# A selective scan on 8 cores: where the input products are kept, when they are made, and which PSUM banks hold B and C

**Trace summary.** How to read it: one execution, slowest core, us unless ns; L and a number is a source line. 1 busy time by engine, 2 the same in 40 slices (tenths; PEclk the granted TensorE clock), 3 DMA queues, 4 the chain that set the end, 5 groups by cost and what they waited for, 6 DMA issues and landing times. The chain is left out here.

```text
span 190.4 us, 3086 instructions; the slowest of 8 cores (188.7 to 190.4 us)
## 1 busy us (share of the span) xinstructions
PE 165.9 (87%) x1168; PEld 80.3 (42%) x1168; DVE 144.7 (76%) x229; ACT 105.8 (56%) x193; POOL 84.9 (45%) x61
## 2 busy tenths in 40 slices
PE   0799999899999999999999999997667579999891
PEld 0343454122222224786457634454335346537440
DVE  0776898899988999758532289999999999953711
ACT  2001586698666698543255879995655646703220
POOL 1000039999995932003005500999667577500010
PEclk9999999999999999999999999999999999999998
DMA  5993000000000000000200013200000000000002
GB/s 147 264 295 114 3 0 5 0 0 5 0 0 3 0 0 0 3 0 5 72 40 0 5 26 84 55 0 0 0 3 0 0 0 0 0 0 3 0 0 55
DMA packets 2478, 5.67 MB, mean 30 GB/s; under 512 B 416, under 2 KB 672, under 8 KB 2464
## 3 DMA queue, kind: packets, MB, share of 16 engines
q1 hardware_dynamic: 2384, 5.35, 9.9%
q10 hardware_dynamic: 80, 0.13, 0.2%
HBM read 4.43 MB, written 0.26 MB: 25 GB/s over the span
## 5 line engine op out<-in xcount | busy, mean ns | idle before, releaser
L1738 POOL TENSOR_TENSOR hc<-hS,cs 128x1024 f32<-128x1024 f32 x15 | 35.3, 2368 | 21.0 <-ACT cs L1647 10.4
L705 POOL TENSOR_TENSOR uS<-eS,vS 128x1024 f32<-128x1024 f32 x14 | 27.1, 1971 | 25.7 <-DVE uS L999 25.7
L1729 DVE TENSOR_TENSOR_SCAN hS<-da,PS 128x1024 f32<-128x1024 f32 x16 | 36.6, 2286 | 1.8 <-ACT da L1640 0.4
L1647 ACT ACTIVATE cs<-PS 128x1024 f32<-128x1024 f32 x15 | 15.4, 1026 | 13.2 <-PE PS L1494 13.0
L1009 DVE TENSOR_TENSOR on<-PS,rden 128x1024 f32<-128x1024 f32 x16 | 19.4, 1214 | 2.1 <-PE PS L931 1.3
L1018 DVE STREAM_TRANSPOSE oT<-on 128x1024 f32<-128x1024 f32 x16 | 19.9, 1246 | 0.6
L1721 DVE TENSOR_TENSOR PS<-dtu,PS 128x1024 f32<-128x1024 f32 x16 | 19.3, 1209 | 0.3 <-PE PS L1476 0.3
L407 PE MATMUL PS<-sel 128*128 128x512 bf16 x69 | 18.7, 380 | 0.0
L1640 ACT ACTIVATE da<-dt,An 128x1024 f32<-128x1024 f32 x16 | 18.2, 1140 | 0.0
L797 ACT ACTIVATE uS<-uS 64x1024 f32<-64x1024 f32 x16 | 16.4, 1053 | 0.6
L931 PE MATMUL PS<-uS,taps 128*32 128x512 f32 x128 | 15.4, 598 | 1.0 <-POOL uS L705 0.7
(11 more groups left out here) (316 smaller groups left out, 265.7 us busy)
## 6 DMA issues: line engine op xcount, KB each, us to landing
x<-in_x SPq DMA_DIRECT2D x3, 512.0 KB, 6.4
x<-in_x SPq DMA_DIRECT2D x2, 256.0 KB, 8.1
cst<-in_consts SPq DMA_DIRECT2D x1, 512.0 KB, 10.2
rope<-in_rope SPq DMA_DIRECT2D x1, 512.0 KB, 3.2
pb<-in_pack_b SPq DMA_DIRECT2D x1, 414.0 KB, 9.4
taps<-in_band SPq DMA_DIRECT2D x1, 256.0 KB, 8.7
sel<-in_select SPq DMA_DIRECT2D x1, 256.0 KB, 10.2
stack<-xhi SPq DMA_DIRECT2D x4, 64.0 KB, 2.0
```

Source lines behind the costliest of these rows:

```text
L705: G.tensor_tensor(*weighted(k, hh), ALU.mult).then_inc(u_pool, 1)
L1729: V.tensor_tensor_scan(hS[:, n % RING, :], da[:, n % RING, :], banks(b_bank(n)), 0.0, ALU.mult, ALU.add).then_inc(scan_done, 1)
L1738: G.tensor_tensor(hc[:, n % HC_RING, :], hS[:, n % RING, :], cs[:, n % CS_RING, :], ALU.mult).then_inc(hc_done, 1)
```

**Starting point.**

- median of 3 runs: 192.01 us (191.94 to 193.97)
- the profiled execution: 192.21 us
- its span on the slowest core: 190.4 us (cores 188.7 to 190.4)
- granted TensorE clock, by core: 0.995 to 1.0
- busy: PE / DVE / ACT / POOL: 87% / 76% / 56% / 45%
- the 16 scans, first start to last start: 111.2 to 164.1 us
- the 16 products, first start to last start: 109.6 to 162.8 us

**Reference program.**

```python
x_dbl = einsum('bld,ed->ble', xi, x_proj_w)
dt = softplus(einsum('blr,dr->bld', x_dbl[..., :1], dt_proj_w) + dt_proj_b)
Bm = x_dbl[..., 1:17]
Cm = x_dbl[..., 17:]
A = -exp(A_log)
def step(h, inp):
    dt_t, B_t, C_t, u_t = inp
    dA = exp(dt_t[:, :, None] * A)
    h = dA * h + dt_t[:, :, None] * B_t[:, None, :] * u_t[:, :, None]
    y = einsum('bdn,bn->bd', h, C_t)
    return (h, y)
...
y = ys + D * xi
y = y * silu(z)
return einsum('ble,de->bld', y, out_proj_w)
```

**Change tried.** The products are written to `bu`, a ring of three tiles in SBUF, and the scan reads them there. From state 3 on VectorE makes the product of state n+1 before the scan of state n. B keeps two pairs of banks for states 0 to 3 and has one pair from state 4 on, freed by the product that read it; C alternates between two pairs. In TensorE's loop the selection of C and the sum over states come one round later than before (`c_select(n)` and `y_sum(n-2)` where it was `c_select(n+1)` and `y_sum(n-1)`), the selection of B for state 4 comes before the loop, and the transpose back comes in round 15. ScalarE copies `z` out of PSUM before the middle part `xmid` of the split instead of after it.

```diff
@@ -1346,7 +1346,8 @@
         RING = 4
         HC_RING, CS_RING = 3, 3
         IN_T = 13
-        BK_C, BK_Y, BK_B = 2, 4, (6, 0)
+        BK_C, BK_Y, BK_B = (0, 2), 4, (6, 0)
+        IN_RING = 3
         BK_LC, BK_PJ, BK_LV, BK_IDLE, BK_X4 = 6, 2, 4, 6, 2
         B_STACK, C_STACK = 0, 2
         PK = 32 * PARTS
@@ -1370,6 +1371,7 @@
         minus = sb2("minus", [P, P], BF16)
         da = sb2("da", [P, RING, T])
         cs = sb2("cs", [P, CS_RING, T])
+        bu = sb2("bu", [P, IN_RING, T])
         hS = sb2("hS", [P, RING, T])
         hc = sb2("hc", [P, HC_RING, T])
         du = sb2("du", [P, T])
@@ -1458,7 +1460,11 @@
 
         def b_bank(n):
 
-            return BK_B[n % 2]
+            return BK_B[n % 2] if n < B_DIRECT else BK_B[0]
+
+        def c_bank(n):
+
+            return BK_C[n % 2] if n else BK_Y
 
         def b_select(eng, n):
 
@@ -1466,8 +1472,10 @@
                 eng.wait_ge(u_ready, HALVES)
             elif n == 1:
                 eng.wait_ge(dt_ready, HALVES)
-            elif n > 1:
-                eng.wait_ge(scan_done, n - 1)
+            elif n < B_DIRECT + 1:
+                eng.wait_ge(bu_done, n - 1)
+            else:
+                eng.wait_ge(bu_done, n)
             if n >= B_DIRECT and (n % N8 == 0 or n == B_DIRECT):
                 eng.wait_ge(stacked[B_STACK + n // N8], 16 * PARTS)
             for h in range(HALVES):
@@ -1476,22 +1484,28 @@
                 ins = E.matmul(PS[:, b_bank(n) + h, :], w, a, start=True, stop=True)
             ins.then_inc(b_full, 1)
 
+        def c_bank_free(eng, j):
+
+            if j == 0:
+                eng.wait_ge(z_ready, 1)
+            elif j == 1:
+                eng.wait_ge(xlo_ready, 1)
+            elif j == 2:
+                eng.wait_ge(bu_done, B_DIRECT)
+            else:
+                eng.wait_ge(cs_ready, j - 1)
+
         def c_select(eng, n):
 
             if n >= C_DIRECT and (n % N8 == 0 or n == C_DIRECT):
                 eng.wait_ge(stacked[C_STACK + n // N8], 16 * PARTS)
-            if n == 0:
-                eng.wait_ge(z_ready, 1)
-            elif n == 1:
-                eng.wait_ge(xlo_ready, 1)
-            else:
-                eng.wait_ge(cs_ready, n)
+            c_bank_free(eng, n)
             if n >= 4:
-                keep_warm(2, BK_C)
+                keep_warm(2, c_bank(n))
             for h in range(HALVES):
                 w, a = ((wB[:, B_DIRECT + n, :, :], u[:, span(h)]) if n < C_DIRECT else
                         (sel[0:PK, n % N8, :], stack[0:PK, C_STACK + n // N8, span(h)]))
-                ins = E.matmul(PS[:, (BK_C if n else BK_Y) + h, :], w, a, start=True, stop=True)
+                ins = E.matmul(PS[:, c_bank(n) + h, :], w, a, start=True, stop=True)
             ins.then_inc(c_full, 1)
 
         def transposed(a, first):
@@ -1585,26 +1599,24 @@
             remainder(xmid)
             c_select(eng, 0)
             b_select(eng, 3)
+            b_select(eng, 4)
             c_select(eng, 1)
             eng.wait_ge(skip_ready, 1)
             eng.wait_ge(cs_ready, 1)
             transposed(du, True)
-            for n in range(1, NS):
-                if 3 < n + 2 < NS:
+            for n in range(2, NS):
+                if 4 < n + 2 < NS:
                     b_select(eng, n + 2)
-                if n + 1 < NS:
-                    c_select(eng, n + 1)
-                if n == IN_T:
+                c_select(eng, n)
+                if n == IN_T + 2:
                     y_back(eng)
-                if n == NS - 2:
-                    eng.wait_ge(pre_ready, 1)
-                    eng.wait_ge(scan_done, NS - 1)
-                    for c in range(2):
-                        E.matmul(PS[:, BK_LC + c, 0:QUARTER], K["centre"], pre[:, part(c)], start=True, stop=False)
-                if n < IN_T:
-                    y_sum(eng, n - 1)
-                if n >= IN_T - 1:
-                    y_sum(eng, n)
+                y_sum(eng, n - 2)
+            eng.wait_ge(pre_ready, 1)
+            eng.wait_ge(bu_done, NS)
+            for c in range(2):
+                E.matmul(PS[:, BK_LC + c, 0:QUARTER], K["centre"], pre[:, part(c)], start=True, stop=False)
+            y_sum(eng, NS - 2)
+            y_sum(eng, NS - 1)
 
             for c in range(2):
                 E.matmul(PS[:, BK_PJ + c, 0:QUARTER], wpjc[:, :], pre[:, part(c)], start=True, stop=False)
@@ -1639,12 +1651,12 @@
                 eng.wait_ge(scan_done, n - RING + 1)
             S.activation(da[:, n % RING, :], dt[:, :], ACT.Exp, scale=An[:, n:n + 1]).then_inc(da_done, 1)
 
-        def c_copy(eng, n):
-
-            eng.wait_ge(c_full, n + 1)
-            if n >= CS_RING:
-                eng.wait_ge(hc_done, n - CS_RING + 1)
-            S.activation(cs[:, n % CS_RING, :], banks(BK_C if n else BK_Y), ACT.Copy).then_inc(cs_ready, 1)
+        def c_copy(eng, j):
+
+            eng.wait_ge(c_full, j + 1)
+            if j >= CS_RING:
+                eng.wait_ge(hc_done, j - CS_RING + 1)
+            S.activation(cs[:, j % CS_RING, :], banks(c_bank(j)), ACT.Copy).then_inc(cs_ready, 1)
 
         def l2_act(eng):
 
@@ -1680,10 +1692,10 @@
                 eng.wait_ge(xd_ps, h + 1)
                 S.activation(xhi[:, span(h)], PS[:, 2 + h, :], ACT.Copy).then_inc(hi_ready, 1)
             decay(eng, 1)
+            eng.wait_ge(z_ps, 1)
+            S.activation(sz[:, :], banks(BK_Y), ACT.Copy).then_inc(z_ready, 1)
             eng.wait_ge(rest_ps, 1)
             S.activation(xmid[:, :], banks(2), ACT.Copy).then_inc(mid_ready, 1)
-            eng.wait_ge(z_ps, 1)
-            S.activation(sz[:, :], banks(BK_Y), ACT.Copy).then_inc(z_ready, 1)
             decay(eng, 2)
             eng.wait_ge(rest_ps, 2)
             S.activation(xlo[:, :], banks(2), ACT.Copy).then_inc(xlo_ready, 1)
@@ -1718,7 +1730,7 @@
         def products(eng, n):
 
             eng.wait_ge(b_full, n + 1)
-            V.tensor_tensor(banks(b_bank(n)), dtu[:, :], banks(b_bank(n)), ALU.mult).then_inc(bu_done, 1)
+            V.tensor_tensor(bu[:, n % IN_RING, :], dtu[:, :], banks(b_bank(n)), ALU.mult).then_inc(bu_done, 1)
 
         def scan(eng, n):
 
@@ -1726,7 +1738,7 @@
             eng.wait_ge(bu_done, n + 1)
             if n >= RING:
                 eng.wait_ge(hc_done, n - RING + 1)
-            V.tensor_tensor_scan(hS[:, n % RING, :], da[:, n % RING, :], banks(b_bank(n)), 0.0,
+            V.tensor_tensor_scan(hS[:, n % RING, :], da[:, n % RING, :], bu[:, n % IN_RING, :], 0.0,
                                  ALU.mult, ALU.add).then_inc(scan_done, 1)
 
         def read_out(eng, n):
@@ -1740,10 +1752,10 @@
 
         def read_last(eng):
 
-            eng.wait_ge(c_full, NS)
+            eng.wait_ge(c_full, NS - 1 + 1)
             eng.wait_ge(scan_done, NS)
             eng.wait_ge(y_sums, NS - HC_RING)
-            V.tensor_tensor(hc[:, (NS - 1) % HC_RING, :], hS[:, (NS - 1) % RING, :], banks(BK_C),
+            V.tensor_tensor(hc[:, (NS - 1) % HC_RING, :], hS[:, (NS - 1) % RING, :], banks(c_bank(NS - 1)),
                             ALU.mult).then_inc(hc_last, 1)
 
         def l2_dve(eng):
@@ -1769,10 +1781,13 @@
                 V.tensor_tensor(dtu[:, span(h)], dt[:, span(h)], u[:, span(h)], ALU.mult).then_inc(dtu_ready, 1)
 
             eng.wait_ge(dtu_ready, HALVES)
-            products(eng, 0)
-            scan(eng, 0)
-            for n in range(1, NS):
+            for n in range(B_DIRECT - 1):
                 products(eng, n)
+                scan(eng, n)
+            products(eng, B_DIRECT - 1)
+            for n in range(B_DIRECT - 1, NS):
+                if n + 1 < NS:
+                    products(eng, n + 1)
                 scan(eng, n)
             read_last(eng)
 
```

**Forecast.** VectorE was taken to bound the kernel from 109.6 to 166.4 us; overlapped hand-overs save 2.0 us over eleven rounds, of which TensorE's later sums leave 0.6 us at the last sum: 191.3 us, range 189.8 to 192.4.

**Outcome.** The kernel now needs 7.8% more time.

| | before | after |
|---|---|---|
| median of 4 runs | 192.91 us | 208.62 us |
| ratio to before | 1 | 1.078 (95% interval 1.073 to 1.084) |
| the profiled execution | 192.21 us | 209.02 us |
| its span on the slowest core | 190.4 us | 207.2 us |
| from the first `dtu` to the first `y2` on VectorE | 60.8 us | 76.0 us |

The account below looks back on a forecast made before the run.

Parts of the forecast that it names:

- PSUM costs these operations nothing that SBUF would give back: VectorE's products and scans: a product with both operands in SBUF took 1220 ns, the one in PSUM 1209.
- the strongest way to the other side: No overlap of adjacent operations or no gain for products: TensorE's later sums start the last sum 1.1 us later, 193.1 us.
- The hand-overs: VectorE's products and scans: with each product a scan ahead, 0.18 us saved a state, round from 3.50 to about 3.32 us.
- 2.0 in one place and 2.2 in another: VectorE's gain from overlapped hand-overs: 2.0 us over eleven rounds; 2.2 us at the sum of state 15 from VectorE alone.
- What reaches the end: TensorE's tail, sums a round later: the sum of state 15 starts near 167.2 us, not 167.79, a gain of 0.6 us.
- The early copy of z: ScalarE: it fills an idle and puts the parts out sooner, but no product waits for them; no size given.

**Why the prediction was wrong.**

**The cause of the loss.** The kernel became 8% slower (208.6 us for 192.9) because the scan came to read both its inputs, the decay and the product, from SBUF, while GpSimd multiplies states by C from SBUF at the same time. The two instructions then take turns instead of overlapping. Alone they take 2.29 and 2.36 us; in the changed kernel 3.26 and 4.33 (median), each ending 2.15 us after the other engine's, and a round of one product and one scan 4.29 us where it was 3.50. The scans' sum rose by 15.0 us. VectorE ended its last scan 12.7 us later than before (70.9 us after the first `dtu`, 58.2 before), as the new order, and products shorter by 0.3 us in all, gave back 2.3; another 2.6 us lie between there and the first `y2`, where TensorE's last sums run later and wait for a read-out that ends late. Shown from three sides: with only the products moved to SBUF, order and banks as before, the kernel took 210.3 us; with the whole change, but GpSimd's multiplications cut to an eighth of their columns from state 3 on, scans from SBUF were at 2.28 us as soon as the full ones were over; with every scan's second input in PSUM the kernel took 192.4 us, ratio 0.997 (the order, the late sums and the early z kept, twelve of the 16 products written to SBUF, C in one pair of banks as before).

The Trainium skill has this rule on its page "SBUF — State Buffer", section "Who interferes with whom": a VectorE instruction with two SBUF inputs contends with a GpSimd instruction that reads SBUF, because its second input comes through a read interface that both share, while one with at most one SBUF input, outside the modes that use both ports, does not. The traces here agree: products (one input in SBUF, one in PSUM) stayed at 1.19 us beside running read-outs, scans with one SBUF input at 2.28, scans with two went to 3.26. One overlap doesn't fit the rule, that of `dtu` and `du` (last section). By the page's section "SBUF: two separate sides" the one that starts first holds the shared ports for its whole instruction. The round of 4.29 us is near to that but 0.36 us below 2.29 + 2.36 = 4.65, so the two do overlap at their edges.

**The step that failed: "PSUM costs these operations nothing that SBUF would give back".** The row was read rightly and used wrongly. It was a VectorE product with both inputs in SBUF, 1220 ns beside 1209 from PSUM, and I took it as proof that the place of an input doesn't matter. But it comes from a stretch in which GpSimd stood still: the page before gives GpSimd's own multiplication there (line 705) 25.7 us of idle, ended by exactly that product (`<-DVE uS L999 25.7`). It shows the price of two SBUF inputs without a neighbour. In the scan stage the same page has GpSimd at work in most of the slices, 2.36 us of every 3.50. The question whether a second engine reads SBUF at that moment was not asked, so the sum had no term for it where the runs show 15.0 us on the scans, the range held no such case, and the strongest way to the other side was sought in TensorE's late sums. The row of GpSimd:

```profile
L705 POOL TENSOR_TENSOR uS<-eS,vS 128x1024 f32<-128x1024 f32 x14 | 27.1, 1971 | 25.7 <-DVE uS L999 25.7
```

**The hand-overs: right, once the collision is gone.** The prediction had the product of the next state made ahead of the scan save 0.18 us a round, 3.50 to 3.32. In the kernel of 192.4 us, with every scan's second input in PSUM, the round was 3.31 us. Up to the end of the last scan VectorE gained 2.5 us there (55.7 us from the first `dtu`, 58.2 before); the prediction had 2.0 in one place and 2.2 in another.

**What reaches the end: right, in the kernel without the collision.** Forecast was that TensorE, a round later with its sums, would give most of it back and leave 0.6 us, with ScalarE's copy `yTs` of the transposed sum at 160.8 us instead of 159.61. Measured in the kernel of 192.4 us: the copy 52.59 us after the first `dtu`, which is 160.83 by the clock of the trace before; from the end of the last scan to the first `y2` 4.35 us where it was 2.59, so 1.76 of the 2.5 us went back, and 0.75 us was left of the stage. Its total, 0.997 (0.993 to 1.001), can't be told from no change; the steps in its trace bear out the forecast for a kernel without the collision. That is not the kernel that was built: these terms are a twentieth of the one that was missing. The copy:

```profile
162.53 1.02 ACT L1709 ACTIVATE yTs<-PS 128x1024 f32<-128x1024 f32 x1 [2.01 <-PE PS L1515]
```

**The early copy of z** was called harmless. It was part of the kernel with the ratio 0.997, in which VectorE's first three products and scans start as long after the first `dtu` as before, within 0.02 us. It was not tried alone.

**What to carry to other kernels.**

A duration in a row is the duration beside whatever ran then. Before an operand moves from PSUM to SBUF, count the SBUF inputs of the VectorE instruction afterwards, and look whether GpSimd reads SBUF in that stretch; if so, price the two as taking turns (here 2.29 + 2.36 us less 0.36), not as overlapping. A product with one SBUF input runs beside the other engine's turn, which is why a round came to 4.29 us here and not to 4.29 + 1.19. A PSUM bank can be worth keeping for a reason that no busy share shows: here the product could be written to SBUF at no cost, but the two-input instruction that reads it was better left one input in PSUM.

**What was not expected of the hardware.**

- A scan's duration says how late it came to the other's turn, and not how slow it is. The first one to meet a read-out came just behind its start (124.60 us, the read-out 124.58 to 126.93) and took 4.48 us; those with a product ahead came 1.11 us before the read-out's end and took 3.26; the last, with no product ahead, took 4.37. Each ended 2.15 us after the read-out's end.
- TensorE's clock did not matter to the changed kernel. It fell from 2.4 to 1.2 GHz for stretches of the stage (the granted clock is 0.66 over 130 to 140 us), and two matmuls of a selection took 1.06 us where they take 0.60. What made it fall is not shown. The scans took 3.26 us at either level, and from the first `y2` to the end both kernels took 21.4 us. Where TensorE's last sums were the path, it did matter: with the second input of the later scans in PSUM and C in one pair of banks, the stage took 65.6 us on the cores with a granted clock of 0.83 in its tail and 63.96 us on those with 1.00.
- Two SBUF inputs did not always collide. The two pieces of `dtu` (VectorE, `dt` times `u`, 0.69 us each) run while GpSimd scales `u` by a column (`du`, 106.23 to 109.07 us in the kernel before) and are not lengthened. By the Trainium skill's rule above they should collide; here the trace decides, and it shows no collision. Why was not tried; spans on GpSimd are rough, and it has one tensor input there, not two.
